# Routing a mixture-of-experts block inside the attention loop, with six expert slots done among the last tiles

### Which function is being tuned?

```python
x = x + attn(layernorm(x), w_qkv, w_proj)          # 16 heads of 32, RoPE, softmax over the 128 tokens of a tile
x = x + wkv(w, u, k=layernorm(x), v=ctx)           # scan over the 128 tokens: running maximum, p, q; y = (A p + E v) / (A q + E)
h = layernorm(x)
topk_s, topk_i = top_k(h @ Wg.T, 2)                # 8 experts
probs = softmax(topk_s)
for e in range(8):
    y += w[..., e] * ((silu(h @ W1[e].T) * (h @ W2[e].T)) @ W3[e].T)    # hidden width 352
x = x + y
```

### What was edited?

1. Routing moves into the loop. The scores of a tile are used in stage 6, in groups of tiles (4, 4, 2, 1, 2, 2, 1): VectorE finds each group's experts, one pair of small matmuls counts earlier tokens of the same expert, and a row number is formed for each token and choice. A running count per expert stands in `before`.
2. The slot table lies in DRAM (`slots_dram`, 128 x 128 entries of id and weight, 16 slots for each expert). GpSimd writes it with two indirect DMAs for each tile (`enter`). The one-hot matmuls and their operands are gone. Loads bring the table back into `tokens`, one for each expert.
3. After tile 10 the first three slots of experts 0 and 1 are fixed: where an expert has fewer than 384 tokens so far, the count is raised to 384 and the rest of the third slot stays empty. These six slots are run among the attention and WKV work of tiles 12 to 15, with both experts' weights loaded and split for it. The main slot loop starts at slot 6.
4. From turn 16 on, each engine's work is written out call by call instead of following from stages.
5. The input x is loaded in pairs of tiles from tile 4 on, and the statistics of its first normalisation are taken pair by pair, where tiles 4 to 9 were one group and 10 to 15 another.
6. Spare rows for empty places lie at the front of the output and of the x rows instead of behind them.

```diff
+EARLY = 6
+PER = 3
...
-        groups = [(0, 1), (1, 4), (4, 10), (10, B)]
+        groups = [(0, 1), (1, 4)] + [(a, a + 2) for a in range(4, B, 2)]
+        picks = [(0, 4), (4, 8), (8, 10), (10, 11), (11, 13), (13, 15), (15, B)]
+        pick_of = {e: g for g, (a, b) in enumerate(picks) for e in range(a, b)}
...
-            for i in range(B + last):
+        def schedule(body, count):
+            for i in range(count):
...
         def slots(eng, body):
-            n = eng.value_load(nslot[0:1, 0:1], min_val=E - 3, max_val=NS - 4) + 3
-            for k in range(3):
-                body(k, True, k >= 1, k >= 2)
-            with eng.Fori(3, n) as k:
+            n = eng.value_load(nslot[0:1, 0:1], min_val=E - 3, max_val=NS - 4) + (EARLY + 3)
+            for k in range(EARLY, EARLY + 3):
+                body(k, True, k >= EARLY + 1, k >= EARLY + 2)
+            with eng.Fori(EARLY + 3, n) as k:
                 body(k, True, True, True)
             body(n, False, True, True)
             body(n + 1, False, False, True)
...
+        def rest_of(eng, e, q):
+            n = 4 * e + turn_of.index(q) + 1
+            eng.wait_ge(s["whi_ok"], n)
+            wait_prev(eng, s["proj_ps"], B if e == 1 else 0)
+            eng.tensor_tensor(wexp[:, e, 1, q * WQ:(q + 1) * WQ], wraw[:, q * WQ:(q + 1) * WQ],
+                              wexp[:, e, 0, q * WQ:(q + 1) * WQ].bitcast(F32), ALU.subtract).then_inc(wlo_ok[q % 2], 1)
...
             return a.rearrange(f"p ({' '.join(names)}) -> p {' '.join(names)}", **dict(zip(names, shape)))
-        top8, idx8 = tmp(B, 8), tmp(B, 8).bitcast(U32)
-        ds12, e12 = tmp(B), tmp(B)
-        idxf, oh = tmp(2, B), tmp(2, B, E)
-        picked3 = tmp(B, E)
-        picked = picked3.rearrange("p b e -> p (b e)")
-        vals = tmp(2 * B, 3)
...
+            def enter(e):
+                g = pick_of[e]
+                if e == 0:
+                    pool.wait_ge(s["table_in"], 16)
+                if e == 11:
+                    pool.wait_ge(s["first_in"], 32)
+                pool.wait_ge(s["dest_ok"], g + 1)
+                pool.wait_ge(s["wt_ok"], 2 * g + 2)
+                for k in range(2):
+                    nc.gpsimd.indirect_dma_start(slots_dram, bass.IndirectOffsetOnAxis(ap=dest[:, 2 * e + k:2 * e + k + 1], axis=0),
+                                                 entry[:, e, k, :], None).then_inc(s["entry_out"], 16)
+            def gather_early(j):
+                pool.wait_ge(s["ids_ok"], 1)
+                if j == 0:
+                    pool.wait_ge(s["xnT_ps"], B)
+                    pool.wait_ge(s["x3_out"], 16 * 11)
+                    pool.wait_ge(s["spare_out"], 32)
+                elif j < EARLY - 1:
+                    pool.wait_ge(s["pt_ps"], 4 * B)
+                else:
+                    pool.wait_ge(s["pv_ps"], 4 * B)
+                    pool.wait_ge(s["sum_ps"], 4 * B)
+                nc.gpsimd.indirect_dma_start(ahead[j], None, x3_dram[0:12 * P, :], bass.IndirectOffsetOnAxis(ap=first_ids[:, j:j + 1], axis=0)
+                                             ).then_inc(early_in[j], 16)
+            def scatter_early(j):
+                pool.wait_ge(s["m_yok"], j + 1)
+                if j == 0:
+                    pool.wait_ge(s["x2_out"], 16 * 11)
+                nc.gpsimd.indirect_dma_start(out[0:12 * P, :], bass.IndirectOffsetOnAxis(ap=first_ids[:, j:j + 1], axis=0), o_sb[:], None,
+                                             compute_op=ALU.add).then_inc(s["m_sc"], 16)
+            enter_first = {9: 0, 10: 2, 13: 4, 14: 6}
+            enter_second = {9: (1,), 10: (3,), 13: (5,), 14: (7,)}
...
                 at(0, rope_k)
-                at(3, y_rows)
-            schedule(body, 3)
-            for j in range(NJ - 1):
-                values(pool, j, "val_ok")
+                if i in enter_first:
+                    enter(enter_first[i])
+                if i < B - 1:
+                    at(3, y_rows)
+                for e in enter_second.get(i, ()):
+                    enter(e)
+            schedule(body, B)
+            enter(8)
+            y_rows(12)
+            enter(10)
+            split_o(14)
+            enter(9)
+            gather_early(0)
+            add_ctx(13)
+            gather_early(1)
+            split_o(15)
+            gather_early(2)
+            y_rows(13)
+            add_ctx(14)
+            gather_early(3)
+            scatter_early(0)
+            gather_early(4)
+            add_ctx(15)
+            scatter_early(1)
+            y_rows(14)
+            enter(11)
+            gather_early(5)
+            scatter_early(2)
+            y_rows(15)
+            enter(12)
+            scatter_early(3)
+            enter(13)
+            enter(14)
+            enter(15)
+            scatter_early(4)
+            scatter_early(5)
...
-            x_group(2)
-            x_group(3)
+            for g in range(2, len(groups)):
+                x_group(g)
+            sp.dma_start(slots_dram, table).then_inc(s["table_in"], 16)
...
+            def first_rows():
+                sp.wait_ge(s["entry_out"], 32 * 11)
+                sp.dma_start(first[:, 0:PER], slot_rows[:, 0:PER]).then_inc(s["first_in"], 16)
+                sp.dma_start(first[:, PER:], slot_rows[:, 16:16 + PER]).then_inc(s["first_in"], 16)
+            def slot_rows_in(e):
+                if e == 0:
+                    sp.wait_ge(s["entry_out"], 32 * B)
+                    sp.wait_ge(s["zero_ok"], 1)
+                    a = 0
+                else:
+                    sp.wait_ge(s["begins_ok"], 1)
+                    sp.wait_ge(s["tokens_in"], 16 * e)
+                    a = sp.value_load(begins[0:1, e:e + 1], min_val=1, max_val=NS - 1)
+                n = B - PER if e < 2 else B
+                c = 16 * e + B - n
+                into = tokens[:, 0:n, :] if e == 0 else tokens[:, bass.ds(a, n), :]
+                sp.dma_start(into, slot_rows[:, c:c + n, :]).then_inc(s["tokens_in"], 16)
...
+                if i == B - 4:
+                    load_half(0, 1)
+            schedule(body, B + 1)
...
+            def rank(g):
+                a, b = picks[g]
+                n = b - a
+                pe.wait_ge(s["picked_ok"], g + 1)
+                pe.wait_ge(s["run_ok"], b)
+                wait_prev(pe, s["sc_ok"], len(gated))
+                wait_prev(pe, s["place_ok"], g)
+                wait_prev(pe, s["short_ok"], len(counted))
+                pe.matmul(att[:, 2, E:E + n * E], at["tri"], picked[:, 0:n, :].rearrange("p b e -> p (b e)"), start=True, stop=False)
+                pe.matmul(att[:, 2, E:E + n * E], at["ones"], before[:, g % 2, 0:n, :].rearrange("p b e -> p (b e)"),
+                          start=False, stop=True).then_inc(s["rk_ps"], 1)
+                ranked.append(g)
...
-            pe.wait_ge(s["oh_ok"], 3)
-            pe.matmul(t0[:, 0:P], at["tri"], picked, start=True, stop=True)
-            pe.matmul(t0[:, P:2 * P], at["ones"], picked, start=True, stop=True).then_inc(s["rk_ps"], 1)
-            for a in range(2 * B):
-                if a % CH == 0:
-                    pe.wait_ge(s["rows_ok"], a // CH + 1)
-                    if a // CH < NJ - 1:
-                        pe.wait_ge(s["val_ok"], a // CH + 1)
-                    else:
-                        pe.wait_ge(s["last_ok"], 1)
-                mm = pe.matmul(vp[:, 0:3 * NS], sel_p[:, a, :], sel_v[:, a].rearrange("p v n -> p (v n)"),
-                               start=a == 0, stop=a == 2 * B - 1)
-            mm.then_inc(s["inv_ps"], 1)
+            schedule(body, B)
...
+            def early_x(j):
+                pe.wait_ge(early_in[j], 16)
+                take_t0("m_xlo")
+                turn(t0[:], ahead[j]).then_inc(s["m_xT"], 1)
+            def early_gate_up(j):
+                e = j // PER
+                pe.wait_ge(wlo_ok[0], 2 * e + 2)
+                pe.wait_ge(wlo_ok[1], 2 * e + 2)
+                pe.wait_ge(s["m_xlo"], j + 1)
+                wait_prev(pe, s["m_h"], j)
+                if j == 0:
+                    pe.wait_ge(s["qT_ok"], B)
+                    pe.wait_ge(s["kA_ok"], B)
+                for g in range(2):
+                    for f in range(KD):
+                        a = f * 2 * FH + g * FH
+                        mm = three(qk_ps[:, g, 0:FH], f, xnT_hi, xnT_lo, wexp[:, e, 0, a:a + FH], wexp[:, e, 1, a:a + FH], f == 0, f == KD - 1)
+                mm.then_inc(s["m_gu"], 1)
...
+            def early_down(j):
+                e = j // PER
+                pe.wait_ge(s["m_hlo"], j + 1)
+                pe.wait_ge(s["o_ok"], B)
+                wait_prev(pe, s["m_yok"], j)
+                for f in range(KF):
+                    n = min(P, FH - f * P)
+                    a = W12 + f * D
+                    mm = three(att[:, 0, :], f, oT_hi[0:n], oT_lo[0:n], wexp[0:n, e, 0, a:a + D], wexp[0:n, e, 1, a:a + D], f == 0, f == KF - 1)
+                mm.then_inc(s["m_y"], 1)
+            score(15)
```

(333 more changed lines are left out.)

394 lines of the change are left out of this document (240 added, 154 removed).

### What does the profiler show before the change?

The page is one execution under the profiler, slowest core; times in us unless marked ns, Lnnn a source line. Parts: engine busy times, 40 slices in busy tenths (PEclk is TensorE's granted clock), DMA queues, the critical chain, the costliest instruction groups (busy, mean ns, idle before and its releaser), DMA issues.

```text
span 706.8 us, 15358 instructions
## 1 busy us (share of the span) xinstructions
PE 604.8 (86%) x4588; PEld 521.5 (74%) x4589; DVE 452.8 (64%) x895; ACT 364.5 (52%) x833; POOL 261.8 (37%) x255
## 2 busy tenths in 40 slices
PE   4679799999999999999864334999999999999981
PEld 3457578888878788888742333899999999999980
DVE  4564788889888888988877893435353554545330
ACT  4355577787887778888764201414242432424120
POOL 1221231233323123332221041456474855657521
PEclk9899899999999999999975555999999999999996
DMA  9600011110111111011411401456565757565442
GB/s 321 239 1 1 1 45 46 62 60 32 60 47 56 50 61 62 31 60 47 187 60 60 145 26 31 115 138 145 140 157 129 190 104 196 124 151 88 76 60 30
DMA packets 24398, 64.21 MB, mean 91 GB/s; under 512 B 2977, under 2 KB 2977, under 8 KB 22305
## 3 DMA queue, kind: packets, MB, share of 16 engines
q1 hardware_dynamic: 15984, 43.96, 18.0%
q0 software_dynamic: 8368, 19.67, 15.1%
HBM read 45.00 MB, written 18.61 MB: 90 GB/s over the span
## 4 chain that ended last, share of the span: by engine, by line
PE 77%; issue 9%; DVE 7%; DMA 3%; POOL 1%; ACT 1%; SPq 0%; POOLq 0%; DVEq 0%; ACTq 0%
PE qk_ps L396 11%; PE qk_ps L398 11%; PE qk_ps L397 10%; PE t L402 7%; PE vp L396 4%; PE vp L397 4%; PE vp L398 4%; PE att L482 4%; PE att L397 3%; PE att L398 3%; PE att L396 3%; PE att L487 3%; PE att L474 2%; PE qk_ps L402 2%; PE att L493 2%
## 5 line engine op out<-in xcount | busy, mean ns | idle before, releaser
L396 PE MATMUL qk_ps<-wbig,xnT_hi 128*128 (+1 forms) x424 | 156.1, 368 | 17.4 <-issue 14.3
L397 PE MATMUL qk_ps<-wbig,xnT_hi 128*128 (+1 forms) x424 | 148.7, 351 | 0.0
L398 PE MATMUL qk_ps<-wbig,xnT_lo 128*128 (+1 forms) x424 | 148.6, 350 | 0.0
L396 PEld LDWEIGHTS qk_ps<-wbig,xnT_hi 128*128 128x128 f32 x424 | 81.9, 193 | 24.7 <-issue 20.4
L398 PEld LDWEIGHTS qk_ps<-wbig,xnT_lo 128*128 128x128 f32 x424 | 81.7, 193 | 6.1
L248 POOL TENSOR_TENSOR yT<-num,rden 128x512 f32<-128x512 f32 x16 | 20.6, 1290 | 175.5 <-issue 143.2
L397 PEld LDWEIGHTS qk_ps<-wbig,xnT_hi 128*128 128x128 f32 x424 | 82.3, 194 | 4.3
L642 ACT ACTIVATE scratch<-att,nb 128x128 f32<-128x128 f32 x256 | 73.3, 392 | 1.9 <-DVE nb L848 1.7
L805 ACT ACTIVATE kT<-qk_ps 128x352 f32<-128x352 f32 x37 | 17.2, 465 | 102.2 <-PE qk_ps L398 102.2
L1170 DVE TENSOR_TENSOR qT<-qk_ps,kT 128x352 f32<-128x352 f32 x37 | 19.4, 525 | 75.9 <-ACT kT L805 75.9
L307 POOL DMA_INDIRECT y_out<-o_sb,ids_out x37 | 59.0, 1594 | 6.0 <-issue 5.7
(11 more groups left out here) (189 smaller groups left out, 1446.2 us busy)
## 6 DMA issues: line engine op xcount, KB each, us to landing
wraw<-w_moe SPq DMA_DIRECT2D x16, 1088.0 KB, 5.3
vT<-ctxT SPq DMA_DIRECT2D x16, 256.0 KB, 2.7
ctx_rows<-ctx SPq DMA_DIRECT2D x16, 256.0 KB, 2.9
y_out<-xres SPq DMA_DIRECT2D x16, 256.0 KB, 2.1
x3n_rows<-x3n SPq DMA_DIRECT2D x16, 256.0 KB, 2.0
xres<-x SPq DMA_DIRECT2D x2, 1536.0 KB, 13.8
scratch<-w_qkv SPq DMA_DIRECT2D x4, 512.0 KB, 7.2
scratch<-w_qkv SPq DMA_DIRECT2D x1, 1024.0 KB, 10.7
```

Source lines behind the costliest of these rows:

```text
L396: pe.matmul(dst, hi[:, k, :], w_hi, start=first, stop=False)
L397: pe.matmul(dst, hi[:, k, :], w_lo, start=False, stop=False)
L398: return pe.matmul(dst, lo[:, k, :], w_hi, start=False, stop=last)
```

### How fast was the old version?

| quantity | value |
|---|---|
| time before, median of 3 (lowest to highest) | 708.17 us (707.54 to 708.75) |
| profiled execution, its own time | 708.78 us |
| profiled execution, span of the trace | 706.8 us |
| TensorE busy (share of the span) | 604.8 us (86%) |
| VectorE busy | 452.8 us (64%) |
| ScalarE busy | 364.5 us (52%) |
| GpSimd busy | 261.8 us (37%) |
| mean granted TensorE clock | 0.924 of full speed |

### What was predicted before the run?

The prediction took TensorE to bound the attention and slot loops, and latency the tail between them. Its sum was 708 - 40 (slots) - 20 (routing) + 24 (tail delay) - 1 (x statistics) + 1 (raised counts) = 672 us, range 654 to 693.

### Faster or slower?

About level: a run takes 0.44% more time than it did.

The changed kernel takes 711.5 us (median of 20 runs, 706.85 to 717.0) against 708.01 us (median of 20, 705.79 to 709.75): ratio 1.0044, 95% interval 1.0028 to 1.0059, so 0.4% slower. The prediction was 672 us (654 to 693) and faster.

What follows compares the result with a forecast made beforehand.

Steps and rivals of the forecast that it cites:

- the delay of the last normalisation is 24 us: Tail between the loops: the six slots' matmuls, splits and small operations delay the last tile's normalisation, estimated at 24 us.
- nothing is added that binds the loop: Attention loop, taken as bound by TensorE at 78.29 of 80 us: the change adds nothing binding there.
- the x statistics in pairs give about 1 us: First normalisation of x: taking its statistics in pairs of tiles saves about 1 us.
- 20 us less: Last normalisation to first expert matmul, 40.3 us before: routing only the last tile takes an estimated 20 us, saving 20.
- 6 x 6.7 = 40 us less: Slot loop, bound by TensorE at 6.7 us a slot: taking six slots out saves 40 us.
- a tail in which TensorE, at the half clock throughout, does the six slots in series: Strongest way to end slower: six slots take 80 us behind the last tile's chain, 728 us; slower given 0.04.

### Why was the prediction wrong?

**The outcome and its main cause.** The change takes 6 of 37 slots out of the slot loop and fills the hole between the loops, and the kernel is still 0.4% slower (711.5 against 708.0 us, 1.0028 to 1.0059). The forecast was 672 us, 654 to 693. The largest single cause that a run shows is the loads of ScalarE's function table, which the forecast put at nothing. The early slots need Silu, and their Silus stand between the logarithms and exponentials of the last tiles. So the tail has 23 table loads of 1.283 us, 29.5 us of ScalarE, where the kernel before had none between its start and the slot loop. With Silu replaced by a plain copy in these slots the loads vanish and the kernel takes 697.4 us (0.9853 of before, 0.9832 to 0.9875): 14.1 us less, enough by itself to turn the sign. It is not the whole miss: 697.4 us still lies above the forecast's 693. In the two profiled executions the terms missed like this:

| term | forecast | measured |
|---|---|---|
| start, x loads in pairs | -1 | -9.9 |
| loop | 0 | +17.3 |
| tail, delay of the last third normalisation | +24 | +40.0 |
| routing behind it | -20 | -15.0 |
| slot loop | -40 | -25.5 |

Positions in the following are those of the profiled executions. The changed kernel's took 717.0 us, 5.5 us above its median. GpSimd's product yT, one for each tile near the end of its WKV, serves as a milestone.

**The tail: "the delay of the last normalisation is 24 us".** This step failed, with the loads as the part it left out. From yT of tile 12 to the last third normalisation the tail grew by 40.0 us (50.6 to 90.6); some 4 of them belong to this slow execution, since with only a later gather moved the same stretch took 86.1 us. The prediction counted the early slots' matmuls, VectorE steps and splits, and nothing for a change of ScalarE's table. With the copy in place of Silu the same stretch takes 72.2 us (353.5 to 425.7), 21.6 more than before. That this is near 24 confirms no working, for the 24 us was an estimate without a sum, made for a tail at the half clock, and the clock rose. From the first Silu's load to the last third normalisation it was 59.7 us, 57.9 with the gather moved, and 44.1 us with the copy: 14 to 16 us are the loads'. The bound in the tail was looked for on TensorE and VectorE. With two of three matmuls of the early slots left out TensorE did 18.8 us less in the tail (81.69 to 62.89 of the 110 us from 350 to 460) and the kernel was no faster (711.95 us). ScalarE was busy 13.64 of 14 us from 386 to 400 and 9.88 of 10 us from 400 to 410.

Most of the price could have been read before the change. The profile before shows one load for the slot loop's first Silu, at 434.80 with 1283 ns, and none in the attention loop; the diff puts Silu into a stretch full of logarithms and exponentials. The count is then made from the order of the calls on ScalarE, six Silus with others between them. It is more than 2 x 6 because, once a Silu has been there, each logarithm and the exponential right behind it load a table each (at 393.39 and 395.33). In the loop, the same pair runs without a load. That last part, 11 of the 23 loads, no row of the profile before would have told. The Trainium skill ("ScalarE activation tables: per-element evaluation and per-set limits", What a function is on this engine) has two functions in different sets one load of 1283 ns apart, and the trace agrees on the time of a load. "ScalarE: Activation LUTs" (Table sets: the hidden batching unit) in the Trainium skill has one load for a logarithm and an exponential behind it, from a set that holds both; here the trace has two, and it decides.

**The loop: "nothing is added that binds the loop".** This was wrong. The 12 tiles from yT 0 to yT 12 take 264.9 us instead of 247.6. TensorE was busy 78.29 of 80 us, and the prediction took it for the only bound. VectorE was at 68.80 of 80 us, in a fixed order in which other engines wait for its results; steps added there delay the whole turn before its share reaches 100%, as doing them twice shows. In the changed kernel it has 74.68 and TensorE 74.75. With the statistics in pairs alone the same stretch takes 253.2 us, so 5.6 us are theirs and 11.7 us are left to the rest, 6.8 of them up to tile 11. With each routing step done twice, the stretch from tile 0 to tile 11 went from 240.2 to 246.2 us and the kernel from 711.5 to 719.95 us; with the table's writes out of the loop it stayed (240.1 us). So VectorE's small steps slow the loop, by 6.0 us when done a second time, and GpSimd's writes do not beyond the 1 us by which executions differ. That the steps make up all of the 6.8 us is likely but not shown. The 4.9 us between tiles 11 and 12 are open: there the splits of the early slots' weights start, and no run took them away.

**The start: "the x statistics in pairs give about 1 us".** The first yT came 9.9 us earlier, 6.7 us of it with the pairs alone. Alone they give no gain as a whole (708.88 us, 0.9999 to 1.0029): the loop takes back 5.6 us. Where the other 3.2 us at the start come from is not shown.

**Routing: "20 us less".** It was 15.0 us less (40.3 to 25.3). The last tile's steps, the writes of its entries and the way back through DRAM take 18.0 us until the first gather starts, and putting that gather ahead of the last early scatter shortened this by 2.0 us; the whole kernel then took 709.48 us, not clearly less.

**The slot loop: "6 x 6.7 = 40 us less".** It gave 25.5 us. The distance between slots is unchanged, but two slots are late, 13.7 of the 14.5 us that are missing, as the starts of Silu show: 478.0, 489.0, 495.6, 502.3, 518.4, then 6.7 us apart (before, from 444.6, always 6.7). The second comes 4.3 us late, since its gate and up products stand in TensorE's order behind the turn of the third slot's rows, whose gather lands at 482.7. The fifth comes 9.4 us late. Since three slots of experts 0 and 1 were done early, only two of each are left, and the split of expert 2's weights, half of it in each of two slots, ends only when its first slot should long be running. The changed kernel's timeline shows TensorE (its weight load) idle for 6.88 us until GpSimd's part of the split is over:

```profile
508.74 2.62 POOL L229 TENSOR_TENSOR wbig<-wraw,wbig 128x1088 f32 x1 [0.22 <-issue]
511.75 0.29 PEld L530 LDWEIGHTS qk_ps<-wbig,xnT_hi 128*128 128x128 f32 x1 [6.88 <-issue]
```

This is read from the trace; no run took the wait away.

**What was right, and what was not.** The number of slots stayed 37, and the routing got shorter. The forecast gave a slower end a chance of 0.04 and named one way to it: a tail in which TensorE, at the half clock throughout, does the six slots in series. The slower end came, but not that way. The clock rose in the tail (0.77 to 1.00 from 386 to 440 us, 0.50 in the same place before), and taking two of three of the slots' matmuls away gained nothing.

### What carries over to other kernels?

Before work is moved into another stage, list for each engine what that stage already does there, ScalarE's functions included: a function of another table costs a load at every turn, and a Silu among logarithms and exponentials cost three loads in places, not one. An engine at 86% in a pipeline of fixed orders is not free; small steps put on it lengthen each turn. And where work is taken from the front of a loop that prefetches, count whether what is left still covers the prefetch.

### What did the runs show of the hardware?

- A table load takes 1.283 us on ScalarE, and the function behind it starts within 0.02 us (393.39 + 1.28, then 394.68). A logarithm and an exponential right after it each loaded a table once Silu had been used, while the same pair ran without loads before it (351.35 and 352.00).
- Small VectorE operations with two operands in SBUF can last far longer than their size when GpSimd works at the same time. The sum of two marks of 8 elements takes 0.165 us at the least, and 2.86 us here, until GpSimd's two operations on 512 elements have ended (334.93 + 1.29, 336.20 + 1.28). A count of 8 elements, 0.153 us at the least, took 3.02 us from 311.52, until the same two operations of GpSimd for the tile before had ended (313.20 + 1.30). This cost of one routing step shows in no count of elements. The Trainium skill ("GPSIMD Engine Reference", key points) names contention of the two engines for VectorE instructions with two SBUF inputs; the trace agrees:

```profile
334.65 2.86 DVE L1218 TENSOR_TENSOR picked<-oh 128x8 f32<-128x8 f32 x1
334.93 1.29 POOL L265 TENSOR_TENSOR oT_lo<-o_sb,oT_hi 128x512 fp32r<-128x512 f32 x1
336.20 1.28 POOL L271 TENSOR_TENSOR xres<-xres,ctx_rows 128x512 f32<-128x512 f32 x1
```

- Less work on TensorE lowered its granted clock: with a third of the early matmuls the mean from 350 to 460 us was 0.68 instead of 0.84 (0.86 in the kernel with the gather moved, which has all its matmuls), and the kernel did not get shorter.
